# Attention with a bias on one core: VectorE takes each side unit one step later, behind that step's additions

## The edit

In each step VectorE now takes, right behind that step's additions and in front of its low half, the side units whose last part TensorE did in the step before. Before, it took those of the step itself, behind the low half. The order of the low halves and the side units among each other stays; a side unit and the next step's additions change places. TensorE's, ScalarE's and GpSimd's programs stay as they are.

```diff
             for step in range(BEGIN, len(steps)):
                 for q in pieces_at[step]:
                     add_bias(pieces[q][3])
+                for e, lo, hi in beside.get(step - 1, []):
+                    if hi == COST[e[1]]:
+                        other(*e)
                 row, at = steps[max(step, 0)]
                 while next_low < len(steps) and next_low <= step + (
                         AHEAD if tile_of(row) < APART_FROM else LOW_AHEAD):
...
                             wo_maxes(r // 2)
                         else:
                             wo_low(r % BODY // 2)
-                for e, lo, hi in beside[step]:
-                    if hi == COST[e[1]]:
-                        other(*e)
             other(QT - 1, "att", 2)
```

## What the kernel has to compute

```python
# x: 2 x 2048 x 512, attn_bias: 16 x 2048 x 2048, 16 heads of 64, one key/value head; null_kv: one more key and value
xn = layernorm(x, g_in)
q = (xn @ Wq).reshape(b, n, H, DH).transpose(0, 2, 1, 3) * scale
kv = xn @ Wkv
k, v = (kv[..., :DH], kv[..., DH:])
...
sim = jnp.einsum('bhid,bjd->bhij', q, k)
...
sim = sim + bias                    # then the causal mask and the key mask
attn = jax.nn.softmax(sim, axis=-1)
out = jnp.einsum('bhij,bjd->bhid', attn, v)
out = out.transpose(0, 2, 1, 3).reshape(b, n, INNER)
out = out @ Wo
return x + layernorm(out, g_out)
```

## Where the time went without the edit

| | before |
|---|---|
| median of 3 runs | 1933.34 us |
| lowest, highest | 1931.27, 1933.92 us |
| profiled execution, its own time | 1927.51 us |
| its span | 1925.5 us |
| TensorE busy | 1727.5 us (90%) |
| TensorE weight loads busy | 1367.8 us (71%) |
| VectorE busy | 1641.6 us (85%) |
| ScalarE busy | 1396.7 us (73%) |
| GpSimd busy | 881.1 us (46%) |
| granted TensorE clock | 0.99 |
| chain that ended last | TensorE 60%, VectorE 18%, issue 10%, ScalarE 9% |

### One profiled run, no edit

The page is one execution under the profiler, slowest core; times in us unless marked ns, Lnnn a source line. Parts: engine busy times, 40 slices in busy tenths (PEclk is TensorE's granted clock), DMA queues, the critical chain, the costliest instruction groups (busy, mean ns, idle before and its releaser), DMA issues.

```text
span 1925.5 us, 60082 instructions
## 1 busy us (share of the span) xinstructions
PE 1727.5 (90%) x22928; PEld 1367.8 (71%) x22928; DVE 1641.6 (85%) x4346; ACT 1396.7 (73%) x2893; POOL 881.1 (46%) x1261
## 2 busy tenths in 40 slices
PE   1689998898989998998998999999999998999997
PEld 1477776777778776776766767777777776776775
DVE  7787887888888978888888888898899888989986
ACT  2486776677777767777777777777778777778784
POOL 2164343232323216676565655564464444446444
PEclk9799999999999999999999999999999999999999
DMA  3132333232322318878768778776768566666662
GB/s 127 34 89 79 89 90 96 70 100 75 107 80 92 109 59 163 168 166 183 167 150 184 162 168 163 159 175 153 154 155 169 146 154 153 141 159 158 166 158 65
DMA packets 324830, 251.96 MB, mean 131 GB/s; under 512 B 276225, under 2 KB 282881, under 8 KB 321538
## 3 DMA queue, kind: packets, MB, share of 16 engines
q1 hardware_dynamic: 322464, 239.39, 51.8%
q10 hardware_dynamic: 2082, 8.73, 2.2%
HBM read 164.18 MB, written 8.39 MB: 90 GB/s over the span
## 4 chain that ended last, share of the span: by engine, by line
PE 60%; DVE 18%; issue 10%; ACT 9%; DMA 1%; POOL 1%; DVEq 0%; POOLq 0%; ACTq 0%
PE tp L727 16%; PE tp L820 12%; DVE ps L1294 8%; PE sp L808 7%; PE sp L810 6%; PE op L844 5%; PE op L848 4%; PE op L846 4%; ACT ps L958 4%; DVE ptl L1054 3%; DVE qa L1054 2%; PE tp L808 2%; ACT pth L908 2%; PE tp L810 2%; ACT qa L908 2%
## 5 line engine op out<-in xcount | busy, mean ns | idle before, releaser
L908 ACT ACTIVATE pth<-tp 128x512 f16<-128x512 f32 (+3 forms) x1024 | 519.6, 513 | 274.3 <-PE tp L820 248.3
L1054 DVE SCALAR_TENSOR_TENSOR ptl<-tp,pth 128x512 f16<-128x512 f32 (+3 forms) x1024 | 599.3, 586 | 5.8 <-ACT pth L908 5.1
L820 PE MATMUL tp<-ident,ps 128*128 128x128 f32 x3328 | 546.7, 277 | 25.5 <-ACT ps L958 19.9
L958 ACT ACTIVATE ps<-ps,lifted 128x1152 f32<-128x1152 f32 (+7 forms) x256 | 417.4, 1630 | 8.3
L820 PEld LDWEIGHTS tp<-ident,ps 128*128 128x128 f32 x3328 | 378.0, 141 | 43.5 <-DVE ptl L1054 22.7
L844 PE MATMUL op<-v,pth 128*128 128x64 f16 x3328 | 394.5, 193 | 5.6 <-DVE ptl L1054 5.2
L844 PEld LDWEIGHTS op<-v,pth 128*128 128x128 f16 x3328 | 307.4, 98 | 129.5 <-DVE ptl L1054 65.0
L808 PE MATMUL sp<-k,qa 128*128 128x512 f16 (+3 forms) x985 | 348.5, 354 | 53.1 <-DVE rowmin L1294 51.2
L848 PE MATMUL op<-v,ptl 128*128 128x64 f16 x3328 | 391.6, 193 | 0.0
L846 PE MATMUL op<-v,pth 128*128 128x64 f16 x3328 | 390.9, 192 | 0.0
L652 POOL CAST hl<-ps 128x512 f16<-128x512 f32 x256 | 156.5, 611 | 492.3 <-ACT ps L958 492.0
(11 more groups left out here) (142 smaller groups left out, 3507.6 us busy)
## 6 DMA issues: line engine op xcount, KB each, us to landing
bs<-in_fside_16xSxS SPq DMA_DIRECT2D x16, 1024.0 KB, 5.3
bs<-in_fside_16xSxS SPq DMA_DIRECT2D x16, 960.0 KB, 5.2
bs<-in_fside_16xSxS SPq DMA_DIRECT2D x16, 896.0 KB, 5.1
bs<-in_fside_16xSxS SPq DMA_DIRECT2D x16, 832.0 KB, 5.8
bs<-in_fside_16xSxS SPq DMA_DIRECT2D x16, 768.0 KB, 5.0
bs<-in_fside_16xSxS SPq DMA_DIRECT2D x16, 704.0 KB, 5.0
bs<-in_fside_16xSxS SPq DMA_DIRECT2D x16, 640.0 KB, 4.7
bs<-in_fside_16xSxS SPq DMA_DIRECT2D x16, 576.0 KB, 4.5
```

Of the source, the lines that this page charges most:

```text
L820: ins = nc.tensor.transpose(unit_bank(n)[:, i * P:(i + 1) * P], ps[:, row % ROWS, kb * P:(kb + 1) * P], ident[:, :])
L908: return nc.scalar.activation(dst, src, ACT.Copy, scale=scale)
L958: nc.scalar.activation(ps[:, row % ROWS, 0:(t + 1) * P], ps[:, row % ROWS, 0:(t + 1) * P], ACT.Exp, bias=most, scale=-1.0, accum_out=rsum[ ...
L1054: return nc.vector.scalar_tensor_tensor(out=dst, in0=src, scalar=scale, in1=hi_half, op0=ALU.mult, op1=ALU.subtract)
```

## Expected

The prediction took TensorE, busy 90% of the span, as the bound where the change acts, with VectorE at 85% close behind. It summed 1933.3 - 26 (waits for additions) + 10 (later side banks) = 1917 us, range 1900 to 1938.

## Measured

The kernel needs nearly the same time, 0.49% less.

The changed kernel takes 1922.64 us (median of 7 runs, 1918.66 to 1925.49) beside 1931.27 us for the kernel before in the same session (7 runs, 1924.90 to 1933.92). The ratio is 0.9951, with a 95% interval of 0.9936 to 0.9967: faster by half a per cent, some 9 us.

A forecast was written before the change was run, and what follows sets the result against it.

The forecast's parts named there:

- VectorE stands idle in front of side units, and additions wait behind that idle time: VectorE idles for ScalarE's high half, 73.1 and 53.6 us; TensorE waits 51.2 and 19.6 us for the additions behind.
- The gain is 26 us, a good third of TensorE's waits for additions, and lies in the late tiles: Of TensorE's 70.8 us of waits for additions, 26 us go, where next-step scores are computed ahead of the side unit.
- In tiles 0 to 7 VectorE only exchanges one wait for another, with 10 us lost at the attention units: Early tiles, scores behind side units: no gain; separately, later side banks cost 0.3 us at 34 attention-half waits, 10 us.
- The strongest way to the other side: Early tiles: 0.73 us more at each of 34 attention-half waits, 25 us; addition waits shrink only 10; 1948 us; slower 0.23.

## Afterwards

### Why the prediction was right, and where its sizes were off

The forecast was faster, 1917 us within 1900 to 1938, from a gain of 26 us and a loss of 10; measured were 1922.64 us. The direction was right. That the total came out 6 us from the forecast is in part luck: the gain was taken 7 us too low and the loss 15 us too low, and the net gain was 8.6 us where 16 had been forecast.

**The cause of the measured 9 us.** (Stretches of equal work are cut below where ScalarE writes the high half of a tile's key unit, once a tile, in the tile before. Side units are the work beside the attention: x transposed, q, k, v, the attention output transposed, and its product with Wo. An addition is VectorE's sum of scores and bias; it frees the scores' bank.) It is a difference of two effects with opposite signs, and what decides between them is the order on TensorE. Where the scores of the next step lie ahead of the side unit in TensorE's program (tiles 8 to 15), they are there while ScalarE still works on the side unit; VectorE's addition fills its own wait, and the change gives 1.65% (ratio 0.9835 with the change in those tiles only). Where they lie behind it (tiles 0 to 7), VectorE has to sit out the side unit, the next transposes and the scores before it may free the side unit's bank, and the change costs 1.35% (ratio 1.0135 with the change there only). With the scores moved behind the side unit in the late tiles too, and nothing else, the change's 21.4 us gain from tile 8's key unit to tile 15's became a 21.9 us loss, and without tile 7's part, from tile 9's key unit on, its 22.9 us gain a 16.8 us loss.

Where TensorE gained and paid is seen by the starts of its matmuls: the time from the start of the matmul in front to the start of the first matmul of each piece of work, summed over a stretch, kernel before and changed kernel. In the last column the scores were moved behind the side unit, with VectorE's old order and then with the change.

| in front of | tile 3's key unit to tile 8's, us | tile 9's to tile 15's, us | the same, scores behind, us |
|---|---|---|---|
| scores | 34.6, 32.9 | 125.8, 81.6 | 67.5, 68.2 |
| products with v | 49.7, 54.4 | 133.6, 149.7 | 189.5, 180.5 |
| side units | 25.7, 40.0 | 28.7, 33.6 | 29.1, 53.1 |
| all other matmuls | 344.3, 349.2 | 583.3, 583.6 | 586.9, 588.0 |

In the late tiles the change takes 44.2 us from in front of the scores and gives back 16.1 at the products with v and 4.9 at the side units. Where the scores lie behind, next to nothing is gained in front of them, and the side units cost 14.3 and 24.0 us.

The sign of each part stands in several traces. From tile 2's key unit to tile 8's the three with VectorE's old order in the early tiles took 513.1 to 514.5 us and the three with the change 531.7 to 535.1. From tile 9's to tile 15's, with the scores ahead, the two with the old order took 871.7 and 873.3 us and the four with the change 847.7 to 849.2.

**VectorE stands idle in front of side units, and additions wait behind that idle time.** Right. The waits for ScalarE at the queries' low halves and the output statistics fell from 126.7 to 25.1 us, and TensorE's waits for additions from 70.8 to 28.2 us.

**The gain is 26 us, a good third of TensorE's waits for additions, and lies in the late tiles.** The place was right, the size somewhat low: the change in tiles 8 to 15 alone took the median from 1930.7 to 1898.0 us, 33 us. TensorE's waits for additions fell by 42.6 us over the run, 60% and not a good third. Against that stands a wait that the prediction did not have: TensorE's wait for the probabilities' low half went from 5.2 to 29.0 us. VectorE no longer held up the scores, and the next thing that TensorE needs from it came to the front. The forecast sized the gain as a share of the waits taken by judgement, without a row for what would wait next.

**In tiles 0 to 7 VectorE only exchanges one wait for another, with 10 us lost at the attention units.** This is the step that failed. The exchange is there (its wait for scores rose from 26.7 to 117.4 us over the run), but it is not neutral, as the side unit's low half now stands behind it. The loss with the change in the early tiles alone was 25 us (1955.9 beside 1930.7), two and a half times the 10 us of the sum; its trace shows 18.5 us between tile 2's key unit and tile 8's (531.7 beside 513.2 us) and 7.5 us from there to tile 9's (131.6 beside 124.0 us). The term was mis-sized in two ways. It took 0.3 us for each of 34 waits for the attention halves; with the whole change these waits grew by 15.0 us, 31.5 to 46.5. And it put the other side units at nothing, where the waits for the low halves of the x and q units grew by 8.7 us, 4.3 to 13.0. Where units follow each other step by step, the bank's release, the next unit's transposes, the scores and the addition form a ring: in tile 4 the turn with scores 512 keys wide went from 2.07 to 3.13 us, that with 128 from 2.07 to 2.19. With the change kept to the attention and x units in the early tiles, beside the late change, 16 us of the loss were there (1914.0 beside 1898.0 us); with the 14 other units of a tile instead, 5 us (1903.1 us), which is not clear of noise in the medians. Those follow each other at a greater distance, so a later release costs little.

Part of the early loss in the trace is the clock. In the stretch from tile 3's key unit to tile 4's TensorE's mean granted clock was 1.00 before and 0.95 after, so for a part of it the lower of its two levels, 1.2 GHz and not 2.4 GHz, and the same 753 matmuls were busy for 60.91 and 64.21 us. The stretches (length; busy us and instructions of TensorE, its weight loads, VectorE, ScalarE, GpSimd; granted clock, DMA share, GB/s), before, after, and with the change in the early tiles only, which has the same programs there as the changed kernel:

```profile
199.21:263.42 64.21, 60.91 (x753) 51.70 (x752) 54.38 (x140) 49.54 (x132) 28.32 (x49) 1.00 0.35 96
```

```profile
198.70:267.17 68.47, 64.21 (x753) 53.18 (x752) 54.44 (x140) 49.80 (x133) 28.03 (x49) 0.95 0.33 90
```

```profile
197.80:263.54 65.74, 61.46 (x753) 51.69 (x752) 54.45 (x140) 49.65 (x133) 27.90 (x49) 1.00 0.33 94
```

So the same programs also ran there at a clock of 1.00, in 65.74 us, and this fall does not belong to the order. Another one does go with VectorE's new order: from tile 6's key unit to tile 7's the clock was 0.98 in the three traces with the change in all of the early tiles and 1.00 in the five others. Over whole runs it was 0.981 to 0.987 in the seven of the changed kernel and 0.986 to 0.991 in the twenty of the kernel before that were run beside the experiments. What of that the longer gaps cause was not tried.

**The strongest way to the other side** was priced at 1948 us, by a whole addition more at each of 34 waits for the attention halves and only 10 us off the waits for additions. Its first half had the size of the early loss, 25 us, though only a part of its place: the waits for the attention halves grew by 15.0 us and not by 25. Its second half did not come: the waits for additions fell by 42.6 us, and the late tiles kept the whole kernel on the fast side.

On TensorE the Trainium skill, page "TensorE: Matmul & The Clock Gate", section "Step-by-step: what each phase is for", says that matmuls stay in program order and that only weight loads are pulled ahead. The trace agrees: in tile 4 the scores at 369.76 us start only behind the attention transposes at 368.83 us, which had waited 1.68 us for their bank, though the scores' own operands did not depend on them.

From tile 9's key unit to tile 15's, 22.9 us shorter, TensorE's idle time fell by only 11.3 us (871.68 - 816.14 = 55.54 to 848.77 - 804.55 = 44.22 us) and its busy time by the other 11.6 us, for the same 11248 matmuls. That is no faster work. The profile gives each product with v 193 ns by a model of its end, while in a stretch without waits they start 0.03 us apart; a matmul that is held up for less than the difference leaves no idle time. By the starts, in the table above, the whole gain lies in front of the scores.

What stays open is how much of the early loss the lower clock makes, and why the clock falls where it does.

### What to carry to other kernels

Before two pieces of work of an in-order engine change places, look up in what order their producer, another in-order engine, makes the inputs: here, with the producer's order held fixed, the consumer was quicker in the order in which the inputs are made, both times (974.3 beside 995.7 us, and 996.6 beside 1018.5 us). Read the traces by stages of equal work; here a 0.5% total was 1.65% gained by the late tiles and 1.35% lost by the early ones, and keeping the change to the stages where the orders agree gave 1898.0 us. Where successive units share one buffer, price a later release by the length of the whole ring from release to release, not by the wait seen before (2.07 to 3.13 us in the turn shown).

### What the runs showed that was not expected

With VectorE's old order, issuing the scores ahead of the side unit in tiles 8 to 15 was worth nothing: without it the kernel took 0.9983 of the time (0.9973 to 0.9993), a little less, and the stretch from tile 8's key unit to tile 15's 996.6 us beside 995.7. From tile 9's key unit to tile 15's, without it, TensorE's time in front of the scores is 67.5 us and not 125.8, and that in front of the products with v 189.5 us and not 133.6. Only together with VectorE's new order does the early issue pay, 974.3 us. Either order changed alone gives no gain in these tiles (995.7 or 1018.5 us beside 996.6), both together give 22 us; a trial of one at a time would have dropped both.
